# Every second group's token product of the expert lists on GpSimd instead of VectorE

## The diff under test

In each list, for odd groups, `token_at` is written by GpSimd instead of VectorE. GpSimd waits for the compare of tiles (`matched`) and, from group 3 on, for the matmuls of group n - 2 (`summed`), and announces its product with a semaphore of its own (`tokens_far`), for which TensorE waits in odd groups. VectorE waits, before it compares tiles into a buffer again, for the product that last read it.

```diff
@@ gpsimd, at the end of its part of route
                 tt(r.weight[:, k, :], r.values[:, :, k], top, ALU.subtract).then_inc(exps, 1)
+            for n in range(1, NG, 2):
+                pool.wait_ge(matched, n + 1)
+                if n >= 3:
+                    pool.wait_ge(summed, n - 1)
+                tt(token_at[1][:, :, :], at_tile[1][:, :, :], group(kit.token_by, n).unsqueeze(1).to_broadcast([P, m.tiles, Q]), ALU.mult).then_inc(tokens_far, 1)
@@ tensor
             for n in range(NG):
                 pe.wait_ge(rows_ready, n + 1)
-                pe.wait_ge(tokens_ready, n + 1)
+                pe.wait_ge(tokens_far if n % 2 else tokens_ready, n // 2 + 1)
@@ vector
             for n in range(NG):
                 s = n % 2
+                if n >= 2:
+                    v.wait_ge(tokens_far if n % 2 else tokens_ready, n // 2)
                 tt(at_tile[s][:, :, :], group(r.slot_tile, n).unsqueeze(1).to_broadcast([P, m.tiles, Q]),
                    kit.iota_by[:, 0:m.tiles, :], ALU.is_equal).then_inc(matched, 1)
                 if n >= 2:
                     v.wait_ge(summed, n - 1)
                 tt(at_row[s][:, :, :], group(r.slot_row, n).unsqueeze(1).to_broadcast([P, P, Q]), kit.iota_by[:, :, :], ALU.is_equal).then_inc(rows_ready, 1)
+                if n % 2:
+                    continue
                 v.wait_ge(matched, n + 1)
                 tt(token_at[s][:, :, :], at_tile[s][:, :, :], group(kit.token_by, n).unsqueeze(1).to_broadcast([P, m.tiles, Q]), ALU.mult).then_inc(tokens_ready, 1)
```

More of the change, by code:

```diff
@@ L744, in route @@
             sem(n) for n in "xn_ready xT_ps xT_ready logits_ps lg_read lg_ready topped kept blank".split())
-        asked, totalled, counted, exps, rows_ready, matched, tokens_ready, summed, listed, te_ready, te_ps = (
-            sem(n) for n in "asked totalled counted exps rows_ready matched tokens_ready summed listed te_ready te_ps".split())
+        asked, totalled, counted, exps, rows_ready, matched, tokens_ready, tokens_far, summed, listed, te_ready, te_ps = (
+            sem(n) for n in "asked totalled counted exps rows_ready matched tokens_ready tokens_far summed listed te_ready te_ps".split())
         X = kit.X
```

## The computation

```python
x = x + _L0_xattn_ref(_layernorm(x, axis=-1), ctx_1024, ctx_1024, ...)
x = x + _L0_ffn_ref(_layernorm(x, axis=-1), ...)
...
# the core of an expert layer (layer 1)
vals, idx = jax.lax.top_k(logits, k)
...
pos = jnp.take_along_axis(jnp.cumsum(oh, axis=0) - 1, flat_e[:, None], axis=1)[:, 0]
kept = pos < capacity
...
slot = flat_e * capacity + pos
...
buf = jnp.zeros((E * capacity + 1, d), x.dtype).at[slot_safe].set(x_rep)
packed = buf[:E * capacity].reshape(E, capacity, d)
h = jax.nn.gelu(jnp.einsum('ecd,edf->ecf', packed, w1) + b1[:, None, :], approximate=False)
expert_out = jnp.einsum('ecf,efd->ecd', h, w2) + b2[:, None, :]
```

## Where the time went without the edit

| What | Value |
|---|---|
| Time, median of three runs | 1406.84 us |
| Profiled execution, its own time | 1402.54 us |
| Its span | 1400.5 us |
| Mean granted clock of TensorE, share of full speed | 0.889 |
| Busy share: PE, PEld, DVE, ACT, POOL | 81%, 62%, 67%, 52%, 42% |
| First list (layer 0), start of its first compare to start of `row_token` | 189.41 to 201.65 us |
| Granted clock from 189.4 to 203.0 us | 0.50 |
| `at_tile`, `at_row`, `token_at` on VectorE, median of 24 each | 458, 689, 458 ns |

### Profiler output for the unedited kernel

One profiled execution on the slowest core, in us unless ns is written; L12 is line 12 of the kernel. 1 busy time (PEld: TensorE's weight loads), 2 busy tenths in 40 slices (PEclk: granted clock), 3 DMA queues, 4 the chain that ended last, 5 costly groups with the idle time before them and its releaser, 6 DMA issues. The chain is left out here.

```text
span 1400.5 us, 33079 instructions
## 1 busy us (share of the span) xinstructions
PE 1129.8 (81%) x10541; PEld 868.6 (62%) x10553; DVE 939.6 (67%) x2868; ACT 722.2 (52%) x1440; POOL 591.7 (42%) x655
## 2 busy tenths in 40 slices
PE   6999849999279839999455797459998589995998
PEld 3666639999146729999432465349997356661333
DVE  5777675665387585666574489676665799865774
ACT  4666536665054425666234555516664356654775
POOL 4222325442772315545376189324543787310000
PEclk9999969999599959999766999659999699996999
DMA  4232012222334212224556142202223422100000
GB/s 114 64 96 66 10 60 69 68 69 59 108 121 165 93 38 67 70 68 69 117 118 124 31 129 81 61 15 69 71 68 75 124 55 60 31 10 3 20 18 24
DMA packets 107591, 97.16 MB, mean 69 GB/s; under 512 B 28497, under 2 KB 89298, under 8 KB 107282
## 3 DMA queue, kind: packets, MB, share of 16 engines
q1 hardware_dynamic: 88818, 56.58, 15.1%
q0 software_dynamic: 13472, 27.37, 8.5%
q10 hardware_dynamic: 5184, 11.72, 2.4%
HBM read 68.07 MB, written 23.86 MB: 66 GB/s over the span
## 5 line engine op out<-in xcount | busy, mean ns | idle before, releaser
L1080 POOL DMA_INDIRECT L_ffn_e_xin<-normed_rows,L_ffn_row_token x224 | 211.6, 944 | 274.7 <-PE L_ffn_e_p_x L1148 189.2
L1117 DVE TENSOR_TENSOR L_ffn_e_hT<-L_ffn_e_p_h,L_ffn_w_b 128x512 f32<-128x512 f32 x224 | 154.9, 692 | 145.2 <-PE L_ffn_e_p_h L1142 144.9
L1142 PE MATMUL L_ffn_e_p_h<-L_ffn_e_xT,L_ffn_e_w 128*128 128x128 f32 x1792 | 243.8, 281 | 0.0
L1154 PE MATMUL L_ffn_e_p_y<-L_ffn_w_w,L_ffn_e_hT 128*128 x1792 | 236.2, 276 | 0.0
L1142 PEld LDWEIGHTS L_ffn_e_p_h<-L_ffn_e_xT,L_ffn_e_w 128*128 128x128 f32 x1792 | 225.4, 198 | 0.0
L1104 ACT ACTIVATE L_ffn_e_hT<-L_ffn_e_hT 128x512 f32<-128x512 f32 x224 | 141.2, 630 | 162.3 <-DVE L_ffn_e_hT L1117 157.8
L1154 PEld LDWEIGHTS L_ffn_e_p_y<-L_ffn_w_w,L_ffn_e_hT 128*128 128x128 f32 x1792 | 217.6, 192 | 0.1
L1100 ACT ACTIVATE L_ffn_e_w<-L_ffn_w_w 128x512 f32 x224 | 137.3, 617 | 86.2 <-PEq L89 74.2
L170 POOL DMA_INDIRECT L_xattn_rows<-expert_rows,slot_back x128 | 128.4, 1003 | 59.3 <-issue 34.3
L349 ACT ACTIVATE L_xattn_PT<-L_xattn_p_t 128x512 f32<-128x512 f32 x128 | 76.3, 596 | 55.8 <-PE L_xattn_p_t L571 55.7
L438 DVE TENSOR_REDUCE L_xattn_mx<-L_xattn_p_s 128x16 f32<-128x1024 f32 x64 | 78.2, 1221 | 37.0 <-PE L_xattn_p_s L540 37.0
(11 more groups left out here) (354 smaller groups left out, 2060.1 us busy)
## 6 DMA issues: line engine op xcount, KB each, us to landing
expert_rows<-L_ffn_e_y SPq DMA_DIRECT2D x224, 64.0 KB, 1.5
L_xattn_cT<-in_ctxT_dram SPq DMA_DIRECT2D x32, 256.0 KB, 3.4
L_ffn_w_w<-in_L_ffn_w_dram SPq DMA_DIRECT2D x14, 512.0 KB, 4.3
normed_rows<-L_ffn_r_xn SPq DMA_DIRECT2D x24, 256.0 KB, 2.3
L_ffn_w_w<-in_L_ffn_w_dram ACTq DMA_DIRECT2D x8, 768.0 KB, 5.2
L_xattn_c<-in_ctx_dram SPq DMA_DIRECT2D x16, 256.0 KB
L_xattn_Km<-L_xattn_KT SPq DMA_DIRECT2D x251, 16.0 KB
L_ffn_e_xin<-normed_rows,L_ffn_row_token POOLq DMA_INDIRECT x224
```

The costliest lines, as they stand in the source:

```text
L1080: nc.gpsimd.indirect_dma_start(out=xin[:, i % D, :], out_offset=None, in_=kit.normed[:, :], in_offset=bass.IndirectOffsetOnAxis(ap=r.row_t ...
L1117: nc.vector.tensor_tensor(hT[s][:, :, :], p_h[s % 2][:, :].rearrange("p (k t) -> p k t", t=P), kit.B1[:, bass.ds(expert[u + 2], 1), :].squ ...
L1142: ins = nc.tensor.matmul(p_h[s % 2][:, k * P:(k + 1) * P], w1[s][:, k * P:(k + 1) * P], xT[:, s, :], start=True, stop=True)
L1154: ins = nc.tensor.matmul(p_y[s % 2][:, 0:C], hT[(s + 2) % D][:, k, :], kit.W2[:, bass.ds(expert[u], 1), k, :].squeeze(1), start=(k == 0), ...
```

## Timing with the edit

The edit cost 0.61% of the run time.

| | before | after |
|---|---|---|
| Device time, median of 20 runs each | 1403.78 us | 1411.39 us |
| Ratio of after to before, 95% interval | | 1.0061, 1.0046 to 1.0076 |
| Span of the profiled execution | 1400.5 us | 1414.5 us |
| List of layer 0, first compare to `row_token` | 12.24 us | 14.63 us |
| List of layer 1 (640 elements) | 12.89 us | 15.57 us |

The kernel became slower by 0.61%, which is 8.6 us of 1403.78. (The ratio, here and in the experiments, is estimated from all runs and is not the quotient of the two medians; that is 1.0054 here, or 7.6 us, and lies in the interval.) The three lists grew by 7.44 us.

The account below looks back on a forecast made before the run. The prediction took VectorE to bound the lists, with GpSimd's product blocking it: 8 x 1.08 + 4 x 1.24 = 13.6 us more. With a little taken off and added to the kernel's time before, this gave 1418 us, range 1408 to 1427 us.

Parts of the forecast that it names:

- The list is on the path: List of tokens for the experts, after routing, before the first expert tile: bound by VectorE, 1.34 us a group, wholly on path.
- The reading of the old trace: VectorE compares up to 1580 ns beside GpSimd's 1594 ns subtraction: one engine waits for the other when both read two tensors.
- the sum without it: In the lists, product at 1.44 us unblocked: ring of product, eight matmuls and handover about 2.7 us, no change.
- the price of the product: GpSimd's product in odd groups of the lists: 1.44 us for 576 elements, 1.60 us for 640, scaled by elements.
- the 3.76 put down: Pair of groups in the lists: 2.32 us of VectorE plus 1.44 us of blocking product, 1.08 us more than before.
- the 13.6 us: Loss over the 12 pairs of the three lists: 8 x 1.08 + 4 x 1.24 us, before a little was taken off.
- The base: Time of the whole kernel before the change, to which the prediction added its increase: 1406.84 us, median of three runs.
- The strongest rival: In the lists, engines don't block, product about 1 us: 4.3 us faster, 1402.5 us; chance of over 0.3% faster 0.06.
- the 4.3 us: Most that the lists can win: 12 x 0.36 us, VectorE going from 2.68 to 2.32 us a pair.

## Looking back

### Why the prediction was right in its mechanism and a little high in its size

The prediction was 1418 us (1408 to 1427), slower at 78%; measured were 1411.39 us, slower by 0.61% with an interval of 0.46 to 0.76%.

**The main cause.** GpSimd's product of two 16-bit tensors and VectorE's 16-bit instructions with two tensors as inputs don't run side by side. In the changed kernel the VectorE instruction that is issued during the product (a compare of tiles of 576 elements) lasts 1.40 us instead of 0.45 us, and the next one starts 0.96 us later. With idle products that nobody waits for, put beside the unchanged lists, another VectorE instruction grew to the same 1.40 us and the three lists took 49.21 us instead of 37.37. With a fill of the same 1.53 us in place of those products, which reads nothing, they took 37.36 us. The change saves VectorE 0.36 us a pair of groups and costs it 0.96: a pair went from 2.68 to 3.26 us. The Trainium skill says the same in "SBUF — State Buffer", section "SBUF: two separate sides": GpSimd shares a pair of ports with VectorE, which a VectorE instruction with two SBUF inputs and a GpSimd instruction that reads SBUF hold in turn, each for its whole length. By that rule, both the 1.40 us beside the product and the 0.45 us beside the fill are as they should be, and so the traces agree. In one point they differ from it: VectorE lost 0.96 us to a product that takes 1.15 us by itself, so not quite the whole length.

**The list is on the path.** The prediction took every microsecond of the lists as one of the kernel. The three lists grew by 7.44 us and the kernel by 8.6 us (6.5 to 10.7), so this holds within the interval.

**Where the 7.44 us are.** From the first compare of a list to its last compare of rows, the time went from 9.75 to 11.50 us in layer 2, which is three pairs at 3.26 us instead of 2.68. From there to `row_token` it went from 2.49 to 3.11 us, because the last product ends later than VectorE's did. Layer 0 is nearly the same (2.39 us more in all, layer 2 2.37), layer 1 with 640 elements a little more (2.68 us). VectorE's small 8-element instruction behind the last group, 0.23 us before, is held up as well: 1.11 us.

**The reading of the old trace.** The prediction took from two lines of the kernel before, a VectorE compare of 512 elements lasting 1580 ns beside a GpSimd subtraction of 1594 ns, that the engines wait for each other. That was the right reading, and it decided the sign: the sum without it was "no change". Two details of it were off. The 424 ns that it set against the 1580 are those of a compare of 256 elements; the like for like is 0.69 us, the first of the two compares of 512. And that the two lengths are nearly equal is chance. The timeline shows it:

```profile
494.12 1.59 POOL L788 TENSOR_TENSOR L_ffn_spread<-L_ffn_logits,L_ffn_top 128x512 f32<-128x512 f32 x1 [4.65 <-DVE L_ffn_chosen L894]
...
494.68 1.58 DVE L899 TENSOR_TENSOR L_ffn_r_M<-L_ffn_chosen,iota 128x512 f16<-128x512 f32 x1
```

The second compare starts 0.56 us behind the subtraction and ends 0.55 us behind its end (496.26 against 495.71 us). The sign of a wait is that end, 0.31 us behind the product's in the changed kernel, and not a length like the other's.

**The step that was mis-sized: the price of the product.** It was put at 1.44 us for 576 elements, scaled from a 32-bit add of 512 elements in 1277 ns. With VectorE held at rest the product took 1.15 us (1.25 us for 640 elements), and beside VectorE's work it delayed VectorE by only 0.96 us: the price was 0.29 us too high, and 0.19 us of the true one doesn't count. With 0.96 in the prediction's own sum, a pair costs 2.32 + 0.96 = 3.28 us instead of the 3.76 put down. By this sum the loss per pair is 0.60 us (0.58 measured) and not 1.08, and the 13.6 us shrink to about 12 x 0.6 = 7.2 us, against 7.44 measured. The Trainium skill ("GPSIMD Engine Reference", section "2.1 Instruction dispatch") gives about 2.5 cycles an element for a two-input operation, from which, with the page's 1.2 GHz, an estimate of 1.20 us follows for 576 elements. The trace of the product alone, 1.15 us, is near it.

**The base.** The prediction added to 1406.84 us, the median of three runs; over 20 runs the kernel before is at 1403.78 us. Of the 6.6 us between forecast and result, 3.1 are that; the other 3.5 are the increase, forecast at 11.2 us (13.6 with a little taken off) and 7.6 us between the two medians.

**The strongest rival** was a product that runs beside VectorE for about 1 us and gives 1402.5 us, 4.3 us less. With fills of 1.03 us together in place of the product, all hand-overs kept, no compare of tiles or rows was held up by GpSimd's work and yet the lists became only 0.60 us shorter. A pair took 2.56 us and not 2.32, which fits VectorE's wait for matmuls that stand behind those that wait for GpSimd. Even with free reads, then, most of the 4.3 us would have gone to the hand-over (fills stand for such a product here; it is not shown with the product itself).

**What stays open.** Which property of the small 32-bit compare on 8 elements lets a GpSimd fill hold it up (0.73 us instead of 0.23), while the 16-bit compares and products keep their 0.45 to 0.7 us beside the same fill, was not tested. The difference between 8.6 us and 7.44 us lies inside the scatter: the same kernel before, profiled twice, differed by 4.6 us outside the lists. In one series the kernel with idle fills came out 0.34% slower with lists unchanged; repeated, it came to 0.10% with an interval of -0.19 to 0.39% that holds both zero and 0.34%, so a small cost outside the lists is not excluded. The kernel with fills and all hand-overs was 0.37% slower though its lists were 0.60 us shorter; its gathers read other rows, and the rise is left open.

### What to carry to other kernels

Before work goes from VectorE to GpSimd, look in the trace for a place where both read SBUF at once. See whether one lasts longer there than the same instruction elsewhere and ends just behind the other's end. If so, the move costs the stage most of GpSimd's duration (here 0.96 of 1.15 us) less what VectorE saves (0.36 us), however idle GpSimd was. Idle time of GpSimd beside VectorE's 16-bit work on two tensors was room for fills here, not for arithmetic on tensors; a 32-bit instruction with one tensor input was held up even by a fill. And for a change of a few microseconds in a long kernel, the length of the stage in the trace, which here repeated to 0.01 us, tells more than the ratio of whole executions.

### What the hardware showed that was not expected

- The span of a GpSimd instruction seems to hold waiting too: the same product has 1.53 us when a VectorE instruction is under way at its start and 1.15 us with VectorE at rest. VectorE's spans hold their waiting as well (1.40 us for a compare of 0.45), so that a busy share rises with nothing more being done: VectorE was busy for 13.49 us of the first list, after 11.21 us before, though with fewer instructions (24 and 27).
- A 32-bit VectorE instruction on 8 elements, with one tensor and a per-partition scalar as inputs, was held up by the product too (0.23 us before, 1.11 us after), and by a fill that reads nothing (0.73 us), which left the 16-bit instructions with two tensors as they were (0.45 us). In the first list of each of these kernels it ends 0.02 to 0.03 us behind GpSimd's instruction.
- The time of whole executions goes with TensorE's mean granted clock: 25 runs of the kernel before lay between 1394.1 us at 0.895 and 1408.44 us at 0.885. Which of the two drives the other is not shown.
